# Routing the second layer batch by batch inside its attention, with a place for every token in each expert's region

### Which function is being tuned?

```python
    h = _layernorm(x, axis=-1) * (1 + ca) + sa
    x = x + ga * _L0_attn_ref(h, key, value, Wqkv, Wproj, bproj)   # 16 heads of 32
    h = _layernorm(x, axis=-1) * (1 + cb) + sb
    x = x + gb * _L0_ffn_ref(h, ...)                               # 8 experts, top 2, capacity 320
...
    h = _layernorm(x, axis=-1) * (1 + ca) + sa
    scores = jnp.einsum('bci,bcj->bij', h, h)
    weights = jax.nn.softmax(scores, axis=-1)
    x = x + ga * jnp.einsum('bij,bcj->bci', weights, h)
    h = _layernorm(x, axis=-1) * (1 + cb) + sb
    router_logits = jnp.einsum('bsh,he->bse', h, Wr)
    probs = jax.nn.softmax(router_logits, axis=-1)
    topk_w, topk_idx = jax.lax.top_k(probs, 2)                     # 8 experts, no capacity
    topk_w = topk_w / jnp.sum(topk_w, axis=-1, keepdims=True)
    # h -> silu(h Wg) * (h Wu) -> Wd in the two chosen experts, added by topk_w
    x = x + gb * out
```

### What was edited?

- `dispatch1` gets a region of 2048 rows for each of the 8 experts, so a token's row is known as soon as the tokens before it are counted. `route1` is gone: `Routing1` works batch by batch within the attention block, on batch b-1 while batch b is attended to, and scatters from the normalised tile itself, which has two copies now; the rows are not stored and loaded again.
- The expert stage looks up where each of its 39 tiles lies before it loads or stores it, and stores its result in the tile's own place.
- `dispatch1` is filled with zeros expert by expert in layer 1's expert stage (8 x 4 MB from SyncE's queue) and no longer in layer 1's attention (10 MB from GpSimd's queue).
- One expert's gate and up weights, not three, are loaded ahead of the expert stage; the rest follow in it. Buffers of the attention lie where the others will come.
- In layer 1's attention the transposed scores are issued in pairs between other work, and the second half of the previous group's sums (`count`) comes after the first pair.

```diff
-        self.dispatch1 = nc.dram_tensor("dispatch1", (TILES1 * P, D), F32, kind="Internal").ap()
+
+
+        self.dispatch1 = nc.dram_tensor("dispatch1", (E * T + SPARE * P, D), F32, kind="Internal").ap()
...
-                stores = [(buf, r) for buf in (k.dispatch, k.dispatch1) for r in range(0, buf.shape[0], 4 * P)]
+                stores = [(k.dispatch, r) for r in range(0, k.dispatch.shape[0], 4 * P)]
...
-                    for buf, r in stores[max(0, 2 * g - 4):max(0, 2 * g - 2)]:
+                    for buf, r in stores[max(0, g - 2):max(0, g - 1)]:
...
                     for s in range(4):
                         ahead(s)
-                    for s in range(4):
-                        score_t(g, s)
+                    score_t(g, 0)
+                    score_t(g, 1)
+                    if g > 0:
+                        count(g - 1, 1)
+                    score_t(g, 2)
+                    score_t(g, 3)
                     ahead(4)
                     ahead(5)
                     score_t(g, 4)
-                    if g > 0:
-                        count(g - 1, 1)
+                    score_t(g, 5)
+                    weigh(g, 0)
                     ahead(6)
                     ahead(7)
-                    score_t(g, 5)
-                    weigh(g, 0)
+                    score_t(g, 6)
+                    score_t(g, 7)
                     ahead(8)
                     ahead(9)
-                    for s in (6, 7, 8):
-                        score_t(g, s)
+                    score_t(g, 8)
+                    weigh(g, 1)
                     ahead(10)
                     ahead(11)
                     score_t(g, 9)
-                    weigh(g, 1)
+                    score_t(g, 10)
                     ahead(12)
                     ahead(13)
-                    for s in (10, 11):
-                        score_t(g, s)
+                    score_t(g, 11)
+                    score_t(g, 12)
                     ahead(14)
                     ahead(15)
-                    for s in (12, 13):
-                        score_t(g, s)
+                    score_t(g, 13)
                     weigh(g, 2)
                     score_t(g, 14)
...
-                    for s in range(7):
+                    for s in range(4):
                         weights(g, s)
                     if g > 0:
                         take_den(g - 1)
-                    for s in range(7, 15):
+                    for s in range(4, 15):
...
-def route1(k, logits, routing, make_scatter, tile_expert, weights):
...
+                        if g == 3 and tiles == 5:
+                            clear_rows(v)
+
+                def clear_rows(v):
+
+                    sp.wait_ge(zeros_ready, 1)
+                    rows = k.dispatch1[0:E * T, :].rearrange("(r p n) d -> r p n d", r=E, p=P)[bass.ds(v - FIRST, 1)]
+                    sp.dma_start(rows.rearrange("a p n d -> (a p) n d"),
+                                 bias.rearrange("p (a d) -> p a d", a=1).broadcast_to([P, T // P, D])
+                                 ).then_inc(rows_cleared, 16)
...
+class Routing1:
...
+    def subtract_top(self, dve, b, router):
+        dve.wait_ge(router.logits_taken, router.before + b + 1)
+        top = self.stat[:, 0, :]
+        self.step(dve, dve.tensor_reduce(top, self.of(b), AX.X, ALU.max))
+        dve.tensor_tensor(self.of(b), self.of(b), top.rearrange("p (t a) -> p t a", a=1).broadcast_to([P, TB, E]),
+                          ALU.subtract).then_inc(self.exp_in, 1)
+
+    def exponentials(self, act, b):
+        act.wait_ge(self.exp_in, b + 1)
+        act.activation(self.of(b), self.of(b), ACT.Exp).then_inc(self.exp_out, 1)
+
+    def choose(self, dve, b):
+        dve.wait_ge(self.exp_out, b + 1)
+
+        for t in range(TB):
+            last = dve.max(self.best[:, t, :], self.of(b)[:, t, :])
+        self.step(dve, last)
+        for t in range(TB):
+            last = dve.max_index(self.index[:, t, :], self.best[:, t, :], self.of(b)[:, t, :])
+        self.step(dve, last)
+        self.step(dve, dve.tensor_copy(self.index_f[:, :, :], self.index[:, :, :]))
+        ids = self.iotas_f[:, 0:E].rearrange("p (e a) -> p e a", a=1).broadcast_to([P, E, TB])
+        for c in range(2):
+            chosen = self.index_f[:, :, c].rearrange("p (a t) -> p a t", a=1).broadcast_to([P, E, TB])
+            dve.tensor_tensor(self.onehot[:, :, c, :], ids, chosen, ALU.is_equal).then_inc(self.onehot_done, 1)
+        both, inv = self.stat[:, 1, :], self.stat[:, 2, :]
+        self.step(dve, dve.tensor_tensor(both, self.best[:, :, 0], self.best[:, :, 1], ALU.add))
+        self.step(dve, dve.reciprocal(inv, both))
+        for c in range(2):
+            self.step(dve, dve.tensor_tensor(self.routing.weight[:, c, b * TB:(b + 1) * TB], self.best[:, :, c], inv,
+                                             ALU.mult))
+
+    def count(self, pe, b):
+        if b == 0:
+            pe.wait_ge(self.consts, 5)
+        pe.wait_ge(self.onehot_done, 2 * (b + 1))
+
+        pe.wait_ge(self.rows_done, b)
+        pe.matmul(self.psum[:, 0, :], self.earlier[:, :], self.onehot.rearrange("p e k t -> p (e k t)"), start=True, stop=True)
+        pe.matmul(self.psum[:, 1, :], self.ones[:, :], self.onehot.rearrange("p e k t -> p (e k t)"), start=True,
+                  stop=True).then_inc(self.counted, 1)
+
+    def rows(self, dve, b):
+        def line(ap):
+            return ap.rearrange("p e k t -> p (e k t)")
+
+        def places(ap):
+            return ap.rearrange("p e k t -> p e (k t)")
+
+        dve.wait_ge(self.counted, b + 1)
+        if b == 0:
+            dve.wait_ge(self.consts, 5)
+        step = self.step
+        step(dve, dve.tensor_copy(line(self.total), self.psum[:, 1, :]))
+        step(dve, dve.tensor_tensor_scan(line(self.incl), self.running.rearrange("p e n -> p (e n)"), line(self.total),
+                                         0.0, ALU.mult, ALU.add))
+        step(dve, dve.tensor_tensor(places(self.rows_of), places(self.incl), places(self.total), ALU.subtract))
+        step(dve, dve.tensor_tensor(line(self.rows_of), line(self.rows_of), self.psum[:, 0, :], ALU.add))
+        step(dve, dve.tensor_tensor(places(self.rows_of), places(self.rows_of),
+                                    self.base.rearrange("p (e a) -> p e a", a=1).broadcast_to([P, E, self.PLACES]), ALU.add))
+        step(dve, dve.tensor_tensor(places(self.rows_of), places(self.rows_of), places(self.onehot), ALU.mult))
+        step(dve, dve.tensor_reduce(self.row.rearrange("p k t -> p (k t)"),
+                                    self.rows_of.rearrange("p e k t -> p (k t) e"), AX.X, ALU.add))
+        dve.tensor_copy(self.routing.gather_row[:, :, b * TB:(b + 1) * TB], self.row[:, :, :]).then_inc(self.rows_done, 1)
+        step(dve, dve.tensor_tensor(self.base[:, :], self.base[:, :], self.incl[:, :, 1, TB - 1], ALU.add))
+
+    def scatter(self, pool, b, norm):
+        pool.wait_ge(self.rows_done, b + 1)
+        for i in range(TB):
+            for c in range(2):
+                pool.indirect_dma_start(
+                    out=self.k.dispatch1,
+                    out_offset=bass.IndirectOffsetOnAxis(ap=self.routing.gather_row[:, c, b * TB + i:b * TB + i + 1], axis=0),
+                    in_=norm.h_tile(b, i), in_offset=None, bounds_check=self.k.dispatch1.shape[0] - 1, oob_is_err=False,
+                ).then_inc(self.scattered[b % 2], 16)
+
+    def wait_scattered(self, eng, b):
+        eng.wait_ge(self.scattered[b % 2], 32 * TB * (b // 2 + 1))
+
+    def tiles(self, dve, sb, tile_expert, weights):
...
+                weights.load_first(sp)
...
-                    for i in range(TB):
-                        sp.wait_ge(norm2.h_ready, norm2.count(b, i + 1))
-                        sp.dma_start(h_rows(b, i), norm2.h[:, i, :]).then_inc(stored, 16)
...
                     norm2.scale(pool, b)
+                    if b > 0:
+                        route.scatter(pool, b - 1, norm2)
+                route.scatter(pool, B - 1, norm2)
+                for b in (B - 2, B - 1):
+                    route.wait_scattered(pool, b)
...
                         turn_and_score(b + 1)
+                    if b > 0:
+                        route.count(pe, b - 1)
                     router.tensor(pe, b)
 
                 turn_and_score(0)
                 for b in range(B):
                     body(b, b == B - 1)
+                route.count(pe, B - 1)
...
+                    if b > 0:
+                        route.exponentials(act, b - 1)
...
+                        act.activation(dummy[:, :], k.eps[:, :], ACT.Exp).then_inc(exp_ready, 1)
                     router.scalar(act, b)
+                route.exponentials(act, B - 1)
...
                         norm1.statistics(dve, b)
+                    if b > 1:
+                        route.subtract_top(dve, b - 2, router)
+                    if b >= EARLY:
                         norm1.columns(dve, b)
```

(196 more changed lines are left out.)

158 lines of the change are left out of this document (11 added, 147 removed).

### What does the profiler show before the change?

The page is one execution under the profiler, slowest core; times in us unless marked ns, Lnnn a source line. Parts: engine busy times, 40 slices in busy tenths (PEclk is TensorE's granted clock), DMA queues, the critical chain, the costliest instruction groups (busy, mean ns, idle before and its releaser), DMA issues. The chain is left out here.

```text
span 2606.8 us, 30366 instructions
## 1 busy us (share of the span) xinstructions
PE 2272.5 (87%) x10163; PEld 1636.0 (63%) x10164; DVE 1172.1 (45%) x1856; ACT 767.6 (29%) x1315; POOL 737.5 (28%) x612
## 2 busy tenths in 40 slices
PE   6995999898999999999999999999968851999970
PEld 4672333346877788988789898877735441566640
DVE  3333788657555443434543434444936730111114
ACT  4221555513322222222332222223224410122211
POOL 0002676643224411212221121123524314000016
PEclk9996999998999999999999999999988865999995
DMA  6537677241344532121331213224262227311115
GB/s 258 210 146 226 152 206 212 73 151 45 126 171 169 193 137 107 66 108 64 142 137 64 108 64 140 95 106 181 73 186 81 73 99 248 117 64 64 64 68 185
DMA packets 105389, 337.80 MB, mean 130 GB/s; under 512 B 10176, under 2 KB 10560, under 8 KB 89088
## 3 DMA queue, kind: packets, MB, share of 16 engines
q1 hardware_dynamic: 79072, 253.31, 29.1%
q0 software_dynamic: 18736, 64.50, 6.8%
q10 hardware_dynamic: 7504, 19.01, 1.8%
HBM read 240.62 MB, written 96.03 MB: 129 GB/s over the span
## 5 line engine op out<-in xcount | busy, mean ns | idle before, releaser
L1372 POOL TENSOR_TENSOR e_w_lo<-e_w_raw,e_w_hi 128x512 fp32r<-128x512 f32 x192 | 263.6, 1373 | 933.6 <-ACT e_w_hi L1589 933.4
L1433 PE MATMUL e_h<-e_x_hi,e_w_hi 128*128 128x512 f32 (+1 forms) x1024 | 364.2, 356 | 26.8 <-DVE e_w_lo L1700 14.7
L1434 PE MATMUL e_h<-e_x_lo,e_w_hi 128*128 128x512 f32 (+1 forms) x1024 | 361.7, 353 | 0.0
L1435 PE MATMUL e_h<-e_x_hi,e_w_lo 128*128 128x512 f32 (+1 forms) x1024 | 361.5, 353 | 0.0
L1710 DVE CAST e_g_hi<-e_g_raw 128x640 fp32r<-128x640 f32 (+1 forms) x192 | 96.5, 502 | 542.7 <-ACT e_g_raw L1581 541.9
L1472 PE MATMUL e_y<-e_w_hi,e_g_hi 128*128 128x512 f32 x832 | 329.9, 396 | 2.6 <-POOL e_w_lo L1372 2.4
L1473 PE MATMUL e_y<-e_w_lo,e_g_hi 128*128 128x512 f32 x832 | 324.8, 390 | 0.0
L1474 PE MATMUL e_y<-e_w_hi,e_g_lo 128*128 128x512 f32 x832 | 324.4, 390 | 0.0
L1581 ACT ACTIVATE e_g_raw<-e_h,e_b_sb 128x512 f32<-128x512 f32 (+1 forms) x256 | 156.1, 610 | 456.6 <-PE e_h L1435 443.6
L1433 PEld LDWEIGHTS e_h<-e_x_hi,e_w_hi 128*128 128x128 f32 x1024 | 194.9, 190 | 57.9 <-DVE e_w_lo L1700 12.9
L1589 ACT ACTIVATE e_w_hi<-e_w_raw 128x512 fp32r<-128x512 f32 x192 | 121.3, 632 | 372.3 <-PE e_y L1474 367.2
(11 more groups left out here) (288 smaller groups left out, 3155.6 us busy)
## 6 DMA issues: line engine op xcount, KB each, us to landing
e_w_raw<-in_w SPq DMA_DIRECT2D x96, 1024.0 KB, 6.9
dispatch<-zero_rows POOLq DMA_DIRECT2D x19, 1024.0 KB, 10.7
qk_parts<-a_parts SPq DMA_DIRECT2D x16, 1024.0 KB, 4.2
a_stacks<-qk_parts SPq DMA_DIRECT2D x32, 512.0 KB, 8.3
wmod_sb<-in_wmod SPq DMA_DIRECT2D x12, 1024.0 KB, 8.6
ctx_t<-dispatch SPq DMA_DIRECT2D x8, 1280.0 KB, 7.6
expert_out<-ctx_t ACTq DMA_DIRECT2D x8, 1280.0 KB, 9.0
e_x<-dispatch SPq DMA_DIRECT2D x39, 256.0 KB, 2.6
```

The source lines that it names most:

```text
L1372: pool.tensor_tensor(w2l[:, c % 2, :], w2_raw[:, c // GROUP % 2, c % GROUP, :], w2h[:, c % 2, :].bitcast(F32), ALU.subtract).then_inc(w2_s ...
L1433: pe.matmul(out, wh[:, c, :], xh[:, c, rows], start=(c == 0), stop=False)
L1434: pe.matmul(out, wh[:, c, :], xl[:, c, rows], start=False, stop=False)
L1435: mm = pe.matmul(out, wl[:, c, :], xh[:, c, rows], start=False, stop=(c == KC - 1))
```

### How fast was the old version?

| what | us |
|---|---|
| time, median of 3 runs (2607.24 to 2612.52) | 2608.12 |
| the profiled execution, its own time | 2608.46 |
| its span, first to last instruction | 2606.8 |
| TensorE matmul busy | 2272.5 (87%) |
| VectorE busy | 1172.1 (45%) |
| ScalarE busy | 767.6 (29%) |
| GpSimd busy | 737.5 (28%) |

### Faster or slower?

New time over old: 0.9914, so faster.

The changed kernel takes 2588.31 us, median of 4 runs (2584.52 to 2595.13), beside 2608.8 us for the kernel before, also of 4 runs: a ratio of 0.9914, 95% interval 0.9896 to 0.9931. The profiled execution of it is its fastest run, 2584.52 us.

The account below looks back on a forecast made before the run. Three places were taken to decide: routing block, layer 2's attention, layer 1's attention. -43 + 36 - 7 = -14, less 1 for spare effects back, gave 2595 us, range 2573 to 2610.

Parts of the forecast that it names:

- the shorter gap before layer 2's experts: Routing block, TensorE idle 59.7 us: only the last batch's part stays, 24 scatters go, arithmetic 13 us less; about -43 us.
- the longer attention of layer 2: Layer 2's attention: about +12.5 us and +4.5 us in each of batches 1 and 2, +2 in the last; +36 in all.
- the order in layer 1's attention: Layer 1's attention: TensorE waits 14.5 us for exponentials between transposed scores; spaced pairs should remove half, -7 us.
- the lookup of a tile's place: Routing block before layer 2's experts: looking up where a tile lies gives 1 us back.
- The step foreseen: Layer 2's attention: VectorE's `rows` waits for TensorE's `count` behind the next batch's scoring; about +12.5 us in batches 1 and 2.
- The rest of a batch's growth: Layer 2's attention: `choose`, 3.5 us, and exponentials ahead of the column step, 1 us, precede the context's first product; twice +4.5.
- The 2 us forecast for the last batch: Layer 2's attention: the last batch's `rows` adds 2 us.
- pairs spaced by other work should remove half: Layer 1's attention: half of TensorE's 14.5 us wait for exponentials between transposed scores goes, -7 us.
- What was taken as nothing: Zero filling in layer 1's experts and the later weights: no cost, since they have slack.

### Why was the prediction right, and which term was mis-sized?

The kernel became 0.86% faster (2588.3 us, ratio 0.9914), and 2595 us with a range of 2573 to 2610 had been forecast. The two large terms, the shorter gap before layer 2's experts and the longer attention of layer 2, were right in mechanism and size; the third, the order in layer 1's attention, was right in direction, but less than half of what it measured. Part of the closeness is luck, since terms that were not foreseen went both ways: in the profiles the projection and experts of layer 1 grew by 7.1 us, and the last stage shrank by 6.0 by chance.

**The main cause.** Routing batch by batch took 42.8 us out of the gap before layer 2's experts and put 35.4 us into layer 2's attention, so it nearly cancelled itself: 7.4 us were left. Most of the net gain is the new order of the transposed scores in layer 1's attention: with the order of before put back into the changed kernel it took 2605.3 us, only 0.3% below the kernel before (ratio 0.997), so the order is worth 0.56%, 14.6 us (some 9 to 20 by the intervals).

**The gap before the experts: forecast -43, measured -42.8.** From the last logits to the first tile's transposes it took 69.69 us, and 26.87 after. The forecast took 24 of the 32 scatters off at 1.28 us each and put the arithmetic on one batch at 7 us; it took 6.8. Landing, barrier and first load grew by 2.4 us, where 1 had been given for the lookup of a tile's place. The scatters of the earlier batches do run earlier, on a GpSimd that was idle there.

**The attention of layer 2: forecast +36, measured +35.4.** A batch grew from 53.4 and 55.4 us to 72.0 and 71.9. The step foreseen was that VectorE would have to finish the rows of the batch before ahead of the norm's columns, while the count that they need stands behind the next batch's scoring on TensorE. The trace has it: a wait of 10.84 us, then 2.2 us of rows, 13.0 where 12.5 had been forecast. The Trainium skill, page "PSUM — Partial Sum Buffer", section "Engine vs sequencer instructions", says that matmuls start and complete in program order; this trace agrees, with the count at 2095.06, right behind 14.62 us of scoring, though its inputs had been there since 2075.6. With the count moved ahead of the scoring and nothing else changed, the wait was gone, a batch took 60.97 us and the kernel 2569.67 us (ratio 0.9832), 21 us less. All of the routing's work was still there, so the rival, that this work as such made the attention longer, does not account for these 11.0 of the 17.5 us by which a batch grew; it does for the other 6.5.

The rest of a batch's growth had been put at 4.5 us: the choice of experts ahead of the context's products and the exponentials ahead of the column step. It measured 2.3 us for the choice, and the way from the statistics to the columns grew from 0.36 to 2.2 us, 4.1 in all. The two timelines show why that way grew. First ScalarE and VectorE before, where the table for the root was loaded during the wait for the statistics:

```profile
2041.50 1.28 ACT L827 ACT_TABLE_LOAD   x1
...
2053.32 0.18 DVE L833 RECIPROCAL n_rstd<-n_sd 128x4 f32<-128x4 f32 x1 [0.36 <-ACT n_sd L827]
```

Then ScalarE in the changed kernel:

```profile
2063.78 0.23 ACT L1884 ACTIVATE logits<-logits 128x32 f32<-128x32 f32 x1 [11.81 <-DVE logits L1879]
2064.03 1.28 ACT L852 ACT_TABLE_LOAD   x1
2065.32 0.30 ACT L852 ACTIVATE n_sd<-n_mean_var,eps 128x4 f32<-128x4 f32 x1
```

The exponentials need another table than the root, so the load for the root, which had been done in idle time, can only come after them and now lies on the path. The Trainium skill, page "ScalarE: Activation LUTs", section "What ACT_TABLE_LOAD costs", gives about 1283 ns for the load; the trace agrees with 1.28 us. The 2 us forecast for the last batch did not show: it took 42.7 us beside 42.8, with the rows' 2.2 us in it and its context matmuls 1.9 us shorter, at a higher clock: 13.97 us at a granted clock of 1.00, beside 15.82 at 0.88. That was luck: with the count moved ahead the same matmuls took 15.92 us at 0.88, and the last batch 44.7 us.

**The order of the transposed scores: forecast -7, measured -17.8. This is the term that was mis-sized.** The step that failed is "pairs spaced by other work should remove half" of TensorE's 14.5 us of waits for exponentials (15.2 over the whole attention). The new order removed nearly all of them, and TensorE's matmuls took less time as well, for which the forecast had no term. TensorE's groups between 229 and 530 us, before and then after (count | busy, mean ns | idle before):

```profile
L615 PE MATMUL a_scores_t<-a_stacks 97*128 97x512 f32 x256 | 107.4, 462 | 25.0 <-ACT a_prob L711 15.2 <-DMA a_stacks<-a_neg_max 9.7
L600 PE MATMUL a_scores<-a_stacks 96*128 96x512 f32 x240 | 82.4, 436 | 0.4 <-issue 0.4
```

```profile
L617 PE MATMUL a_scores_t<-a_stacks 97*128 97x512 f32 x256 | 103.8, 457 | 12.6 <-DMA a_stacks<-a_neg_max 10.8 <-ACT a_prob L717 1.8
L602 PE MATMUL a_scores<-a_stacks 96*128 96x512 f32 x242 | 80.3, 423 | 1.3 <-DMA a_stacks<-qk_parts 0.9 <-issue 0.4
```

The waits for exponentials fall from 15.2 to 1.8 us, by 13.4, while those for loads grow by 1.1 and 0.9, so TensorE idles 11.4 us less in this stage. The other 6.4 of the 17.8 us are busy time: 255.92 us for the same 1280 matmuls, beside 262.31. With the old order put back it was 262.15 again. The mean lengths in the lines above say little of that, since they hold the first groups at a lower clock; at a granted clock of 1.00, between 300 and 500 us, the scores go from 422 to 415 ns and the transposed ones stay at 448. More of it is overlap: two scores matmuls in a row span 0.63 us in the timeline where one alone takes 0.40, so they overlap by some 0.17 us, and a wait between them takes that away too. With 30 waits fewer (35 and 5) that makes about 5 of the 6.4 us, an estimate from these figures that no run tested. Two banks and an exponential of 0.6 us bear a pair every 1.2 us, an estimate from these times, and the new list puts 0.5 to 1.6 us of other matmuls between the transposed scores of a group, beside the time of the pair itself, so little is left to wait for. A rival, that the ten zero stores which left GpSimd's queue did this, falls: with twenty stores back and the new order kept, the kernel took 2590.3 us and a group still 15.9 us, and with ten stores and the old order the attention took 294.60 us, as before.

**What was taken as nothing.** The zero filling in layer 1's experts shows no cost: with it and the old attention order that stage took 1392.33 us, beside 1391.55 before, one profile each. With the new order the same stage took 1396.8 to 1400.0 us in three profiles, 5 to 8 us more, for which the forecast had no term; the last section says where it lies. The experts of layer 2 won 1.9 us. The last stage is 6 us shorter in the profile of the changed kernel, but 71.3, 71.2 and 71.9 us with the count moved, with the old order and with twenty stores, all with the same code there, beside 70.8 before. Of its 32 indirect loads on GpSimd, most about 1 us long, two took 5.2 us in the changed kernel's profile and three 5.2 to 5.8 us in each of the others; it is chance, and the profiled run is 3.8 us below the median.

### What carries over to other kernels?

When work is spread into an earlier stage, follow each new wait to the engine that has to serve it and to the place of that service in its list: four short matmuls behind 14.6 us of scoring cost 11 us per batch, and one move gave 21 us back. Where a buffer has two banks, count the consumer's time for two and place enough other work between pairs to fill it; here 13.4 of 15.2 us of waits went, and a forecast of half was too careful. Both rest on this one kernel, and which part of the new order removed the waits was not separated.

### What was not expected?

In the profiles the gain in layer 1's attention is partly given back in the next stage. Between its first matmul and the end of layer 1's experts TensorE's same 6412 matmuls are busy 1336.26 us, 7.1 more than before (1329.17). The granted clock shows where. Stretches of 80 us, begun 80 us after the projection's first matmul (span, TensorE, its weight loads, VectorE, ScalarE and GpSimd busy, granted clock, DMA share, GB/s): before, the changed kernel, the one with the old order put back, and the one with the zero stores put back.

```profile
604.15:684.15 80.00, 72.33 (x348) 58.95 (x346) 52.70 (x74) 30.87 (x47) 29.90 (x21) 0.95 0.30 102
```

```profile
588.47:668.47 80.00, 72.79 (x319) 59.06 (x318) 48.60 (x69) 28.23 (x44) 27.68 (x20) 0.86 0.27 102
```

```profile
606.08:686.08 80.00, 72.59 (x347) 59.24 (x346) 51.42 (x74) 30.67 (x46) 29.96 (x21) 0.95 0.27 102
```

```profile
589.49:669.49 80.00, 72.62 (x333) 59.31 (x332) 48.87 (x69) 29.81 (x45) 28.61 (x20) 0.91 0.28 101
```

A mean of 0.86 and not 0.95 takes 0.09 x 80 = 7 us of full-speed time from these 80, with the same share of busy time. Both profiles with the old order have 0.95, and of the three with the new one two have 0.86 and one 0.91. Why more of the stage runs at 1.2 GHz after the denser attention was not tried and stays open; five profiles are few, and chance is not excluded. It would fit that undoing the order cost 14.6 us and not 17.8, but that difference is within the intervals. The 2 to 3 us by which the changed kernel and all three variants of it are longer ahead of the attention, where the list of work was not changed, were not followed up either.
